# Attention products in plain fp32, with v kept once and the global rows computed transposed

### What does this kernel compute?

```python
mask = (jnp.abs(q_pos - kv_pos) < 32) | (q_pos < 16) | (kv_pos < 16)
scores = jnp.einsum('bhqd,bhkd->bhqk', q, k) * SCALING + where(mask, 0.0, -inf)
attn = softmax(scores, axis=-1)
out = jnp.einsum('bhqk,bhkd->bhqd', attn, v)
x = x + out @ Wo + experts(xn)
```

### What was edited?

Queries (`qT`), keys (`kw`), values (`vf`, `vb`) and transposed probabilities (`pT`, `pgT`) are kept once, as plain fp32, instead of as two fp32r parts, and each product of them is one plain fp32 matmul instead of three. VectorE's subtractions for their low parts go; the copies of q, v and the probabilities stay on ScalarE, and the copy of k moves to VectorE. The transposes and the weighted values wait for ScalarE's copy (`pt_hi`) instead of VectorE's subtraction (`pt_lo`). The weighted values of the global rows are computed transposed, with 128 x 128 of v stationary and 16 probability columns moving, 9 matmuls for each head, so that `global_columns` and its operands go. `vb` is filled by two DMAs per pair instead of four.

```diff
@@ -60,9 +60,10 @@
 NEXT = 6
 LATE = 4
 NU = len(UNITS)
-BY_ACT = [u for u in UNITS if u[:2] in ("sg", "up")]
+BY_ACT = [u for u in UNITS if u[:2] in ("sg", "up") or u[0] in "qv"]
 BY_DVE = [u for u in UNITS if u not in BY_ACT]
 NA, ND = len(BY_ACT), len(BY_DVE)
+NEXT_A, NEXT_D = 5, 1
 V_TILES = [(0, 3), (3, 5), (5, 7), (7, 9)]
 NS = 2 * NT
...
@@ -160,10 +161,10 @@
         ebias = s0("ebias", [P, 2, 2, EXPERTS])
         dnb_sb = s0("dnb_sb", [EXPERTS, H])
         xT = [s0(f"xT{n}", [P, KC, TP], F32R) for n in "hl"]
-        qT = [s0(f"qT{n}", [P, HALF + T], F32R) for n in "hl"]
-        kw = [s0(f"kw{n}", [P, NT, KW], F32R) for n in "hl"]
-        vp = [s0(f"vp{n}", [P, VT, 2 * HD], F32R) for n in "hl"]
-        vb = [s0(f"vb{n}", [P, NT, 2 * HD], F32R) for n in "hl"]
+        qT = s0("qT", [P, HALF + T])
+        kw = s0("kw", [P, NT, KW])
+        vf = s0("vf", [P, VT, 2 * HD])
+        vb = s0("vb", [P, NT, 2 * HD])
         sm = s0("sm", [P, 2, KW])
         pr = s0("pr", [P, 2, 2 * P])
         nm = s0("nm", [P, 2])
@@ -173,10 +174,8 @@
         gs = s0("gs", [GR, 1])
         gr = s0("gr", [GR, 1])
         pg = s0("pg", [GR, TP])
-        pgT = s0("pgT", [P, VT, 2, GR], F32R)
-        og = s0("og", [2 * GR, 2 * HD])
-        og_sum = s0("og_sum", [2 * GR, 2, GLOBALS])
-        pT = [s0(f"pT{n}", [P, 2, 2 * P], F32R) for n in "hl"]
+        pgT = s0("pgT", [P, VT, GR])
+        pT = s0("pT", [P, 2, 2 * P])
         oT = [s0(f"oT{n}", [P, 2, T], F32R) for n in "hl"]
         wo_raw = s0("wo_raw", [P, 2, H])
...
@@ -402,14 +397,10 @@
             with sp.Fori(0, PAIRS) as i:
 
 
-                sp.wait_ge(stage_read_dve, read_dve(i - 1, "v3"))
-                for n in range(2):
-
-                    sp.dma_start(vb[n][0:WIN - P, :, :].bitcast(F32), vp[n][0:WIN - P, 1:VT, :].bitcast(F32))\
-                        .then_inc(vb_ready, 16)
-                    sp.dma_start(vb[n][WIN - P:KB, :, :].bitcast(F32),
-                                 vp[n][HALF:HALF + GLOBALS, 0:1, :].bitcast(F32).broadcast_to([GLOBALS, NT, 2 * HD]))\
-                        .then_inc(vb_ready, 16)
+                sp.wait_ge(stage_read_act, read_act(i - 1, "v3"))
+                sp.dma_start(vb[0:WIN - P, :, :], vf[0:WIN - P, 1:VT, :]).then_inc(vb_ready, 16)
+                sp.dma_start(vb[WIN - P:KB, :, :],
+                             vf[HALF:HALF + GLOBALS, 0:1, :].broadcast_to([GLOBALS, NT, 2 * HD])).then_inc(vb_ready, 16)
 
             sp.wait_ge(w_lo, after(PAIRS - 2, NW, 7))
             for n, w in enumerate((l1["Wk"], l1["Wv"], l1["Wr"])):
...
@@ -597,25 +583,19 @@
                     act.wait_ge(stage_full, full(i, "k1"))
                 split_hi(i, n, qkv_pieces[n])
 
-            def q_hi(i, j):
+            def q_copy(i, j):
                 act.wait_ge(stage_full, full(i, f"q{j}"))
                 act.wait_ge(scores_full, after(i, NS, NT * (2 - j)))
-                nc.scalar.activation(qT[0][:, HALF:HALF + T], stage_of(f"q{j}"), ACT.Copy, scale=-SCALE)\
-                    .then_inc(qkv_hi, 1)
-
-            def k_hi(i, j):
-                act.wait_ge(stage_full, full(i, f"k{j}"))
-                for dst, src in k_windows(kw[0], stage_of(f"k{j}")):
-                    ins = nc.scalar.activation(dst, src, ACT.Copy)
-                ins.then_inc(qkv_hi, 1)
-
-            def v_hi(i, v):
+                nc.scalar.activation(qT[:, HALF:HALF + T], stage_of(f"q{j}"), ACT.Copy, scale=-SCALE)\
+                    .then_inc(stage_read_act, 1)
+
+            def v_copy(i, v):
                 a, b = V_TILES[v]
                 act.wait_ge(stage_full, full(i, f"v{v}"))
                 if v == 0:
                     act.wait_ge(pv_done, after(i, NP, NP))
                 src = stage_of(f"v{v}")[:, 0:(b - a) * 2 * HD].rearrange("p (t n) -> p t n", n=2 * HD)
-                nc.scalar.activation(vp[0][:, a:b, :], src, ACT.Copy).then_inc(qkv_hi, 1)
+                nc.scalar.activation(vf[:, a:b, :], src, ACT.Copy).then_inc(stage_read_act, 1)
 
             for n in range(3):
                 next_qkv(-1, n)
...
@@ -676,7 +656,7 @@
                 def probs_hi(n):
                     act.wait_ge(pt_full, after(i, NP, n + 1))
                     act.wait_ge(pv_done, after(i, NP, n - 1))
-                    nc.scalar.activation(pT[0][:, n % 2, :], ps_t[:, 0:2 * P], ACT.Copy).then_inc(pt_hi, 1)
+                    nc.scalar.activation(pT[:, n % 2, :], ps_t[:, 0:2 * P], ACT.Copy).then_inc(pt_hi, 1)
 
                 def head(j):
                     for s in range(NT):
@@ -712,14 +692,12 @@
                                 even_expert(i, {4: 0, 5: 1, 7: 2}[s])
                     probs_hi(NT * j + NT - 1)
                     if j == 0 or more:
-                        q_hi(i, 1 - j)
+                        q_copy(i, 1 - j)
                     if j == 1:
                         act.wait_ge(pt_full, after(i, NP, NP))
-                        nc.scalar.activation(pgT[:, :, 0, :], ps_t[:, 0:VT * GR].rearrange("p (t g) -> p t g", t=VT),
+                        nc.scalar.activation(pgT[:], ps_t[:, 0:VT * GR].rearrange("p (t g) -> p t g", t=VT),
                                              ACT.Copy).then_inc(pt_hi, 1)
                     hidden_hi(j, 1)
-                    if j == 0 or more:
-                        k_hi(i, 1 - j)
                     act.wait_ge(pv_done, after(i, NP, NT * (j + 1)))
                     if j == 0:
                         act.wait_ge(stage_full, after(i, NU, 0))
@@ -727,16 +705,12 @@
 
                 def global_outputs():
                     act.wait_ge(pv_done, after(i, NP, NP))
-                    nc.scalar.activation(og[:], ps_s[0:2 * GR, 0:2 * HD], ACT.Copy).then_inc(og_copied, 1)
-                    if more:
-                        v_hi(i, 0)
-                    act.wait_ge(gcols_full, i + 1)
                     nc.scalar.activation(oT[0][:, :, 0:GLOBALS],
-                                         ps_t[:, 0:2 * GLOBALS].rearrange("p (j c) -> p j c", j=2), ACT.Copy)\
+                                         ps_s[:, 0:2 * GLOBALS].rearrange("p (j c) -> p j c", j=2), ACT.Copy)\
                         .then_inc(out_hi, 1)
                     if more:
-                        for v in range(1, 4):
-                            v_hi(i, v)
+                        for v in range(4):
+                            v_copy(i, v)
 
                 head(0)
                 head(1)
@@ -968,22 +942,23 @@
                                                scT[:, t * P:(t + 1) * P], dnb_sb[:], start=True, stop=True)
                     ins.then_inc(bias_full, 1)
             pe.wait_ge(bias_added, 1)
+            pe.wait_ge(stage_read_act, read_act(-1, "v3"))
 
             def body(i, more):
                 def scores_of(j, s):
                     n = NT * j + s
                     pe.wait_ge(smax_done, after(i, NS, n))
-                    three(ps_s[:, 0:KW], [qT[m][:, HALF + s * P:HALF + (s + 1) * P] for m in range(2)],
-                          [kw[m][:, s, :] for m in range(2)], True, True).then_inc(scores_full, 1)
+                    nc.tensor.matmul(ps_s[:, 0:KW], qT[:, HALF + s * P:HALF + (s + 1) * P], kw[:, s, :],
+                                     start=True, stop=True).then_inc(scores_full, 1)
 
                 def global_scores(j):
 
                     u = f"sg{j}"
                     stage_free(i, u)
                     for h in range(2):
-                        ins = three(stage_of(u)[:, h * 512:(h + 1) * 512],
-                                    [qT[n][:, HALF * (1 - j):HALF * (1 - j) + P] for n in range(2)],
-                                    [kw[n][:, 4 * h:4 * h + 4, HALF:HALF + P] for n in range(2)], True, True)
+                        ins = nc.tensor.matmul(stage_of(u)[:, h * 512:(h + 1) * 512],
+                                               qT[:, HALF * (1 - j):HALF * (1 - j) + P],
+                                               kw[:, 4 * h:4 * h + 4, HALF:HALF + P], start=True, stop=True)
                     ins.then_inc(stage_full, 1)
 
                 def expert_piece(j, s):
@@ -1010,7 +985,7 @@
 
                 def transposed(n):
                     pe.wait_ge(p_norm, after(i, NS, n + 1))
-                    pe.wait_ge(pt_lo, after(i, NP, n))
+                    pe.wait_ge(pt_hi, after(i, NP, n))
                     for b in range(2):
                         ins = nc.tensor.transpose(ps_t[:, b * P:(b + 1) * P], pr[:, n % 2, b * P:(b + 1) * P],
                                                   ident[:])
@@ -1019,19 +994,19 @@
                 def weighted_values(j, t):
                     n = NT * j + t
                     hs = slice(j * HD, (j + 1) * HD)
-                    pe.wait_ge(pt_lo, after(i, NP, n + 1))
+                    pe.wait_ge(pt_hi, after(i, NP, n + 1))
                     if t == 0:
                         pe.wait_ge(out_lo, after(i, 3, j))
                         if j == 0:
```

(137 more changed lines are left out.)

### What did one profiled run look like?

One profiled execution on the slowest core, in us unless ns is written; L12 is line 12 of the kernel. 1 busy time (PEld: TensorE's weight loads), 2 busy tenths in 40 slices (PEclk: granted clock), 3 DMA queues, 4 the chain that ended last, 5 costly groups with the idle time before them and its releaser, 6 DMA issues.

```text
span 975.0 us, 17461 instructions
## 1 busy us (share of the span) xinstructions
PE 890.4 (91%) x5653; PEld 778.2 (80%) x5668; DVE 739.2 (76%) x1649; ACT 436.0 (45%) x929; POOL 258.9 (27%) x219
## 2 busy tenths in 40 slices
PE   4889899989998999899899989999998699888888
PEld 2678798879887988888798879888888677887877
DVE  4668858885888588778958885887688688777765
ACT  2345425552654356345525552654345254233331
POOL 6222403140314123223404140313110201243532
PEclk9989899989998999999999989999998989999999
DMA  4140130013101210320130012101300200113131
GB/s 148 39 88 11 66 55 32 11 65 54 43 0 65 54 43 13 81 57 11 64 54 32 11 65 54 43 0 42 77 2 1 78 11 1 45 45 89 44 89 44
DMA packets 25881, 44.49 MB, mean 46 GB/s; under 512 B 2912, under 2 KB 19696, under 8 KB 24832
## 3 DMA queue, kind: packets, MB, share of 16 engines
q1 hardware_dynamic: 19712, 23.20, 10.5%
q0 software_dynamic: 6144, 20.98, 6.3%
HBM read 32.63 MB, written 1.05 MB: 35 GB/s over the span
## 4 chain that ended last, share of the span: by engine, by line
PE 44%; issue 24%; DVE 18%; ACT 6%; POOL 4%; DMA 2%; DVEq 1%; ACTq 1%; SPq 0%; POOLq 0%
PE stage L877 11%; PE stage L879 10%; PE stage L878 10%; DVE pg L1484 3%; DVE ff L1502 3%; POOL edwl L559 3%; DVE sm L1458 2%; DVE pTl L1471 2%; PE ps_s L1073 2%; PE ps_o L878 2%; ACT ff L664 2%; ACT pr L644 2%; PE ps_o L879 1%; PE ps_t L1015 1%; PE ps_o L877 1%
## 5 line engine op out<-in xcount | busy, mean ns | idle before, releaser
L644 ACT ACTIVATE pr<-sm,nm 128x208 f32<-128x208 f32 x128 | 59.7, 466 | 192.6 <-DVE nm L1458 192.4
L877 PE MATMUL stage<-xTh,guwh 128*128 128x512 f32 x256 | 104.6, 409 | 3.7 <-DVE acc L1536 3.7
L500 POOL TENSOR_TENSOR guwl<-gu_raw,guwh 128x512 fp32r<-128x512 f32 x32 | 41.7, 1316 | 242.4 <-ACT guwh L585 242.3
L879 PE MATMUL stage<-xTh,guwl 128*128 128x512 f32 x256 | 101.6, 397 | 0.0
L878 PE MATMUL stage<-xTl,guwh 128*128 128x512 f32 x256 | 101.0, 395 | 0.0
L1536 DVE SCALAR_TENSOR_TENSOR acc<-stage,scores,acc 128x256 f32<-128x256 f32 x128 | 53.1, 477 | 39.6 <-PE stage L879 39.6
L514 POOL TENSOR_TENSOR hhl<-ff,hhh 128x1024 fp32r<-128x1024 f32 x16 | 38.3, 2391 | 162.7 <-ACT hhh L674 162.7
L1015 PE MATMUL ps_t<-ident,pr 128*128 128x128 f32 x256 | 50.8, 280 | 26.1 <-DVE pTl L1471 25.3
L877 PE MATMUL stage<-dnwh,hhh 128*128 128x256 f32 x256 | 74.2, 290 | 0.3
L1015 PEld LDWEIGHTS ps_t<-ident,pr 128*128 128x128 f32 x256 | 33.6, 142 | 50.5 <-DVE pTl L1471 34.1
L878 PE MATMUL stage<-dnwl,hhh 128*128 128x256 f32 x256 | 72.5, 283 | 0.0
(11 more groups left out here) (403 smaller groups left out, 3052.7 us busy)
## 6 DMA issues: line engine op xcount, KB each, us to landing
gu_raw<-in_L_ffn_gate_up_proj POOLq DMA_DIRECT2D x16, 512.0 KB, 3.7
dn_raw<-in_L_ffn_down_proj POOLq DMA_DIRECT2D x16, 256.0 KB, 3.7
vbh<-vph SPq DMA_DIRECT2D x8, 512.0 KB, 4.6
vbl<-vpl SPq DMA_DIRECT2D x8, 512.0 KB, 7.6
eg_raw<-in_L_ffn_w_gate SPq DMA_DIRECT2D x16, 176.0 KB
eg_raw<-in_L_ffn_w_up SPq DMA_DIRECT2D x16, 176.0 KB
ed_raw<-in_L_ffn_w_down SPq DMA_DIRECT2D x16, 176.0 KB
qkv_raw<-in_L_attn_Wq POOLq DMA_DIRECT2D x8, 256.0 KB, 2.9
```

The source lines that it names most:

```text
L500: nc.gpsimd.tensor_tensor(piece[1], piece[2], piece[0].bitcast(F32), ALU.subtract).then_inc(w_lo, 1)
L644: nc.scalar.activation(pr[:, n % 2, 0:KW], sm[:, n % 2, :], ACT.Exp, bias=nm[:, n % 2:n % 2 + 1], scale=-1.0, accum_out=rs[:, n % 2:n % 2 ...
L877: nc.tensor.matmul(out_, a[0], b[0], start=start, stop=False, skip_group_check=True)
L879: return nc.tensor.matmul(out_, a[1], b[0], start=False, stop=stop, skip_group_check=True)
```

### How long did it take before?

| | before |
|---|---|
| time, median of 3 (lowest to highest) | 968.54 us (967.76 to 969.03) |
| span of the profiled execution | 975.0 us |
| PE busy | 890.4 us (91%) |
| PEld busy | 778.2 us (80%) |
| DVE busy | 739.2 us (76%) |
| ACT busy | 436.0 us (45%) |
| POOL busy | 258.9 us (27%) |
| mean granted TensorE clock | 0.961 of full speed |

### What happened to the run time?

Faster: a run takes 6.7% less time than it did.

| | before | after |
|---|---|---|
| time, median (lowest to highest) | 968.78 us (967.76 to 972.18) | 904.87 us (903.57 to 906.66) |
| ratio, 95% interval | | 0.9327 (0.9299 to 0.9354) |
| span of the profiled execution | 975.0 us | 902.6 us |
| PE busy | 890.4 us | 848.8 us |
| DVE busy | 739.2 us | 662.7 us |

The kernel became 64 us faster, outside the range of 911 to 948 us.

What follows compares the result with a forecast made beforehand. The prediction took TensorE, busy 91% of the span, to set the pace. From 968.5 us it subtracted 9 (TensorE's work), 22 (the transposes' wait on VectorE) and 8 (granted clock), giving 929.5 us, range 911 to 948.

Steps and rivals of the forecast that it cites:

- VectorE also loses other subtractions, priced at nothing.: On VectorE, the q, v and probability subtractions go; beyond the wait and clock gains this was priced at nothing more.
- The wait: 25 us, of which 22 go.: Probability transposes wait on VectorE's low-part subtraction, 25 us in 16 pieces; waiting only for ScalarE's copy and normalisation saves 22 us.
- The clock gives back 8 us.: After such a stop TensorE's granted clock fell to 0.59 over 8 us, losing over 3 us; not every pair, so -8 us.
- TensorE's work becomes 9 us shorter.: TensorE's matmuls: weighted values -27 us, scores +3, global scores +9, global values +6; net about -9 us.
- the price of a plain fp32 record: TensorE time per fp32 record: 0.25 us for 256 columns, estimated 0.12 for 128, 0.20 for 208, 0.49 for 512.
- The rival, that a plain fp32 matmul pays its weight load in series,: On TensorE, 128-column records cost 0.25 us, weighted values 1.0 us (+38 us), total about 990 us; slower given 0.07.

### Why was the prediction wrong: right about the causes, too small in all three terms, and other waits priced at nothing?

The forecast was 929.5 us: 9 us from TensorE's shorter work, 22 us from a wait on VectorE, 8 us from the granted clock, and nothing from VectorE's other subtractions. The kernel took 904.87 us instead of 968.78. In the two traces the loop became 67 us shorter. Some 14 us of that are shorter matmuls, 24 us the wait at the transposes, 9 us other waits, and 14 us the clock. The 6 us that are left are probably short waits that the modelled ends of matmuls hide.

**The main cause.** About half of the 64 us is TensorE's stop at the end of every pair and the half clock behind it. There the transposes of the probabilities waited for VectorE's subtraction of a low part, and that subtraction stood behind a glu step which took 3.5 us instead of 0.7. One such stop in the old kernel, VectorE's row of the glu step, the subtraction behind it, and TensorE's wait of 3.12 us:

```profile
478.24 3.48 DVE L1502 SCALAR_TENSOR_TENSOR ff<-ff 128x512 f32<-128x512 f32 x1
481.64 0.41 DVE L1471 TENSOR_TENSOR pTl<-ps_t,pTh 128x256 fp32r<-128x256 f32 x1
...
482.11 0.44 PE L1015 MATMUL ps_t<-ident,pr 128*128 128x128 f32 x2 [3.12 <-DVE pTl L1471]
```

With all matmuls and all subtractions of the old kernel kept, and only the order of VectorE and ScalarE changed so that the low parts of all probabilities are subtracted ahead of that step, the kernel took 937.5 us, 34 us less (ratio 0.9638, 0.9587 to 0.9689). In the changed kernel the glu step still takes up to 3.53 us, but TensorE's waits at the transposes are down to one of 1.7 us. The other 30 us is shorter matmul work and smaller waits: a steady pair without half clock takes 82.0 us in the changed kernel and 85.9 us in the reordered old one, 2.9 us of that TensorE's busy time and 1.0 us its idle time.

**"VectorE also loses other subtractions, priced at nothing."** This step failed: a term was put at nothing that was not nothing. With 128 subtractions put back into the changed kernel at the head of each tile's softmax, 0.37 us each and awaited by nobody, it took 935.2 us: 30 us more for 47 us of VectorE's work. TensorE then waited 8 us for the normalised probabilities, and half clock came back in every pair. VectorE was busy for 76% of the span before, but over the last tile of a head it is the later engine, and work there costs time. The subtractions that the change took away stood at other places, so their own worth is not measured by this; the waits below are what the traces show of it.

**"The wait: 25 us, of which 22 go."** Right for this wait, which fell from 25.3 to 1.7 us, and too small for the waits together: TensorE's whole idle time in the loop fell from 36.0 to 3.5 us. Waits of 3.7 us (for accumulations on VectorE), 3.3 us (one, in the first pair, for the DMA of v's low part) and 1.5 us (for v's subtraction), which stood below it in the same list, nearly all went as well and had been left out of the sum.

**"The clock gives back 8 us."** Right in direction, and too small: about 14 us, as half clock lasted 51 us of the loop before and 24 us after. Behind six of the eight stops of the old order the clock was at half for 6.8 us or more; behind the stop shown above:

```profile
483.50:490.50 7.00, 7.00 (x28) 5.51 (x27) 4.98 (x8) 3.19 (x7) 1.44 (x2) 0.52 0.33 112
```

In the reordered old kernel, without the stop, the loop's mean was 0.99. What the forecast did not have is that the new matmuls take some of this back: in the first two pairs of the changed kernel half clock came right behind the 36 small matmuls of the global rows, 10 us of it, with no stop ahead of them.

**"TensorE's work becomes 9 us shorter."** Right in direction, and too small: the changed matmuls give some 14 us, read from start to start. A tile's step went from 2.62 to 2.40 us, 28 us over 128 tiles, where the forecast had 24. The global scores of a first head went from 1.41 to 1.71 us, and those of a second head, with a wait in them, took 2.02 us in both kernels, so they cost 2 us more over eight pairs, where the forecast had 9. The global values and their sum over columns went from 2.5 to 3.94 us, 11 us over eight pairs, where the forecast had 6.

The step that failed here was the price of a plain fp32 record. It was taken as 0.25 us for 256 columns from a row of eight records that lasted 1.99 us, which holds the modelled end of the last one; in that row most of them start 0.216 us apart. So the global scores of a head were priced at 1.96 us instead of 1.71. The Trainium skill ("FP8 and Floating Point Precision", section TensorE Precision Notes) says that true fp32 makes four passes through the array; here a plain fp32 product of 512 columns took 1.71 / 2 = 0.86 us against 0.23 us for one fp32r matmul, 3.7 times. One price erred the other way: the 36 records of the global values took 3.94 us, not 3.2, so 0.11 us each with 16 columns, as much as the records with 128 columns of a tile's weighted values (0.45 / 4).

The loop's windows leave about 21 us, and the steady pairs 23 us, for TensorE's busy time. What they hold beyond the 14 us lies at least in part between matmuls that the change left alone: in the reordered old kernel two tile steps of a pair took 2.82 and 2.94 us, where steps with the same matmuls took 2.61, and the projections of q, k and v, the same in both kernels, took 19.2 us of a pair against 18.1.

**The rival, that a plain fp32 matmul pays its weight load in series,** did not come: it put a tile's weighted values at 1.0 us, they took 0.45 us, and TensorE's step per tile went from 2.62 to 2.40 us.

**How the parts hang together.** The stop, the clock and the new matmuls are not terms that add. With the wait put back into the changed kernel it took 999.4 us, 95 us more, and so lost more than the whole change had given; that also puts back the 128 subtractions that are waited for, 0.42 us each, so their load and the wait are not told apart by it. Behind the stop the clock was at half for 10 us, and right after the 36 matmuls that move only 16 columns, during which TensorE was busy all the time, it fell again for 6 us. With the wait put back and the global values computed the old way, 256 columns moving, the second stretch was gone and the kernel took 975.0 us. Without the wait the two forms differed by little (904.9 and 909.5 us, with overlapping intervals): the new form saved 1.2 us a pair at full clock, and lost about as much over the loop to half clock, of which the old form had none. With the wait in place neither form of the changed kernel was faster than the kernel before, so the shorter matmuls paid only because the wait went with them. What exactly lets the clock fall after the small matmuls was not isolated.

**Why the glu step was slow.** In the old kernel's trace VectorE's first glu half lasted from 478.24 to 481.72 us, while GpSimd ran its own subtractions from 478.62 to 482.84 us:

```profile
478.62 2.54 POOL L500 TENSOR_TENSOR guwl<-gu_raw,guwh 128x512 fp32r<-128x512 f32 x2
481.12 1.72 POOL L500 TENSOR_TENSOR dnwl<-dn_raw,dnwh 128x512 fp32r<-128x512 f32 x1
```

The Trainium skill ("SBUF — State Buffer", section SBUF: two separate sides) says that a VectorE instruction with two SBUF inputs and a GpSimd instruction that reads SBUF share one pair of ports, which is an exclusive lock: one of them waits until the other is done. The traces agree: the glu half ended 0.56 us after the second GpSimd subtraction, and alone it takes 0.69; with the glu step moved behind GpSimd's work no half of it took over 0.69 us; and added subtractions took up to 2.7 us with both operands in SBUF, but at most 0.43 us with one in PSUM. By the Trainium skill (the same section) the lock goes to whichever starts first; by its record the glu half had started 0.38 us ahead of GpSimd and still was the one that waited, so the trace does not bear out that part, as far as GpSimd's rough times can tell.

### What carries over to other kernels?

A short stop of the engine that sets the pace can be worth more than its length, as half clock followed it in six of eight pairs here; before matmuls are made cheaper, look at which instructions stand behind a slow one in the order of the engine that TensorE waits for. Moving one of them by one place gained nothing here, as the stop went to the next in the queue; moving all of them, and ScalarE's copies with them, gained 34 us without touching a matmul. And an engine that is busy for three quarters of the span can still be the late one at the spot that counts: price work at that spot, not by the average.

### What did the runs show of the hardware that was not expected?

- Half clock can follow matmuls as well as a stop. After 36 plain fp32 records that move 16 columns (3.9 us, TensorE busy throughout) the granted clock was 0.50 to 0.52 for 3.4 to 6.8 us: with the wait put back, in seven of eight pairs; with added VectorE work, behind stops of 0.4 us; and in the first two pairs of the changed kernel, where TensorE had not been idle for more than 0.15 us at a time in the pair. In the five steady pairs behind these it stayed at 1.00, so it does not fall every time. With 18 records that move 256 columns in their place no stretch at half clock began behind them, with the stop and without it.
- A VectorE subtraction of 128x312 constants from SBUF took from 0.47 to 2.70 us in the same loop, by what GpSimd was doing: the 37 that overlapped one of GpSimd's subtractions took 1.76 us on average, the other 91 at most 0.48 us.
